# Twenty-four empty instructions ahead of the vector engine's loop in the second layer

**Profile.** How to read it: one execution, slowest core, us unless ns; L and a number is a source line. 1 busy time by engine, 2 the same in 40 slices (tenths; PEclk the granted TensorE clock), 3 DMA queues, 4 the chain that set the end, 5 groups by cost and what they waited for, 6 DMA issues and landing times. The chain is left out here.

```text
span 2872.9 us, 61983 instructions
## 1 busy us (share of the span) xinstructions
PE 2457.7 (86%) x17032; PEld 1571.2 (55%) x17033; DVE 2026.1 (71%) x5677; ACT 1410.4 (49%) x2864; POOL 1300.9 (45%) x2065
## 2 busy tenths in 40 slices
PE   4699999999999958999700289999999999999998
PEld 3577888888788735776500024444444444444444
DVE  4778888888888733333268478877777877777883
ACT  3334444443444313444323157666666666666764
POOL 1356666566666634666667223333333223333321
PEclk9899999999999978999955589999999999999999
DMA  3233232323323325555388222222222222222220
GB/s 124 82 118 82 74 89 71 86 74 80 84 74 88 68 81 122 134 132 137 103 256 270 62 64 77 76 68 72 76 70 73 69 74 73 72 76 68 76 56 18
DMA packets 338969, 262.10 MB, mean 91 GB/s; under 512 B 166848, under 2 KB 300000, under 8 KB 338720
## 3 DMA queue, kind: packets, MB, share of 16 engines
q1 hardware_dynamic: 312736, 219.75, 28.8%
q0 software_dynamic: 26112, 41.13, 4.4%
HBM read 105.46 MB, written 123.83 MB: 80 GB/s over the span
## 5 line engine op out<-in xcount | busy, mean ns | idle before, releaser
L2107 ACT ACTIVATE big<-ps,cst 128x384 int32<-128x384 f32 x1152 | 604.8, 577 | 240.2 <-PE ps L1918 237.8
L2215 DVE TENSOR_REDUCE negmax<-ps 128x1 f32<-128x384 f32 x1152 | 582.1, 547 | 178.5 <-PE ps L1896 131.0
L340 PE MATMUL ps<-ffx,wa_hi 128*128 128x384 f16 x1152 | 378.1, 329 | 8.3 <-DVE h L1148 6.0
L1932 PE MATMUL ps<-big 128*32 128x384 f32 x2304 | 253.8, 513 | 0.4 <-ACT big L2107 0.4
L914 ACT ACTIVATE silu<-ps 128x384 f32<-128x384 f32 x192 | 94.3, 491 | 254.3 <-PE ps L340 254.0
L778 PE MATMUL ps<-wdown,gu 128*128 128x192 f32 x1152 | 203.7, 328 | 1.8 <-DVE pos_odd L1119 1.1
L1439 DVE TENSOR_TENSOR gu<-ps,stacks 128x512 f32<-128x512 f32 x56 | 58.8, 1050 | 199.7 <-PE ps L1316 199.7
L340 PEld LDWEIGHTS ps<-ffx,wa_hi 128*128 128x128 f16 x1152 | 112.4, 98 | 146.3 <-issue 81.6
L778 PEld LDWEIGHTS ps<-wdown,gu 128*128 128x128 f32 x1152 | 189.8, 191 | 2.4 <-issue 1.2
L340 PE MATMUL ps<-ffx,wa_lo 128*128 128x384 f16 x576 | 188.5, 327 | 0.0
L340 PE MATMUL ps<-ffx,wb_hi 128*128 128x384 f16 x576 | 188.3, 327 | 0.0
(11 more groups left out here) (360 smaller groups left out, 6263.8 us busy)
## 6 DMA issues: line engine op xcount, KB each, us to landing
big<-routed_y_scratch SPq DMA_DIRECT2D x32, 576.0 KB, 4.9
h_scratch<-h SPq DMA_DIRECT2D x48, 288.0 KB, 4.3
h2r<-h_scratch SPq DMA_DIRECT2D x32, 288.0 KB, 4.2
base_scratch<-h SPq DMA_DIRECT2D x32, 288.0 KB
big<-base_scratch SPq DMA_DIRECT2D x32, 288.0 KB, 3.1
h_even<-h_scratch SPq DMA_DIRECT2D x32, 288.0 KB, 2.7
parts_scratch<-decay SPq DMA_DIRECT2D x96, 96.0 KB, 1.8
parts_scratch<-qk_min SPq DMA_DIRECT2D x192, 48.0 KB, 2.0
```

Source lines behind the costliest of these rows:

```text
L340: last = nc.tensor.matmul(out_, w, a, start=i == 0, stop=i == len(terms) - 1)
L1932: last = nc.tensor.matmul(ct[k * 32:k * 32 + 32], v1[par_][m][:, at:at + 2 * DH], pT[(4 * s + k) % 12].bitcast(F32), start=m == 0, stop=m ...
L2107: nc.scalar.activation(pT[n % 12], T[n % 2], ACT.Relu, scale=LOG2E * BITS, bias=cst[:, K_QSC:K_QSC + 1]).then_inc(p_ready.sem, 1)
L2215: nc.vector.tensor_reduce(negmax[:, s % NT, h % 2, h // 2:h // 2 + 1], S[n % 2], AX.X, ALU.max, negate=True).then_inc(max_ready.sem, 1)
```

**Old kernel.**

| what | value |
|---|---|
| time, median of 3 runs | 2874.94 us (2873.68 to 2875.36) |
| the profiled execution | 2874.73 us, span 2872.9 us |
| TensorE matmul busy | 2457.7 us (86%) |
| VectorE busy | 2026.1 us (71%), 5677 instructions |
| ScalarE busy | 1410.4 us (49%) |
| GpSimd busy | 1300.9 us (45%) |
| chain that ended last, by engine | TensorE 36%, issue 3%, VectorE 3%, ScalarE 2% |
| mean granted clock of TensorE | 0.935 |

**Task.**

```python
def _L1_attn_ref(x, Wq, bq, Wk, bk, Wv, bv, Wo, bo):
    xq = fake_quant_sym8(x)
    Q = (xq @ Wq + bq).reshape(B, N, H, D).transpose(0, 2, 1, 3)
    ...
    logits = jnp.einsum('bhnd,bhmd->bhnm', Q, K)
    attn = integer_approx_softmax(logits)
    ctx = jnp.einsum('bhnm,bhmd->bhnd', attn, V)
    return ctx @ Wo + bo
...
h = _L0_tok_ref(x)
h = h + _L0_attn_ref(_layernorm(h, axis=-1), ...)
h = h + _L0_ffn_ref(_layernorm(h, axis=-1), ...)
h = h + _L1_attn_ref(_layernorm(h, axis=-1), ...)
h = h + _L1_ffn_ref(_layernorm(h, axis=-1), ...)
```

**Change tried.** A helper `fill` emits n empty instructions, each an increment of a semaphore that nobody waits for. Twenty-four of them are put on VectorE at the start of its code for the second layer, ahead of the wait for the quantisation scale. They are executed once. Nothing in the loop is changed; its instructions lie 24 places further on in VectorE's instruction stream.

```diff
@@ -141,6 +141,11 @@
         def stand(eng):
 
             eng.sem_inc(passed, 1)
+
+        def fill(eng, n):
+
+            for _ in range(n):
+                stand(eng)
 
         def live(b):
 
@@ -2331,6 +2336,7 @@
                             if k == 1 and s == 8 and n3:
                                 quantise(b + 3, 3)
 
+                fill(dve, 24)
                 dve.wait_ge(allmax_ready.sem, allmax_ready.nth(0))
                 nc.vector.tensor_scalar(qscale[:], allmax[:], 1.0 / 127.0, 1e-8, ALU.mult, ALU.max).then_inc(qscale_ready.sem, 1)
                 dve.wait_ge(qscale_ready.sem, qscale_ready.nth(0, 1))
```

**Effect.** Change in run time: -1.4%.

| | before | after |
|---|---|---|
| median | 2874.31 us (2868.86 to 2875.36) | 2832.23 us (2831.23 to 2838.36) |
| ratio | | 0.9862 (95% interval 0.9843 to 0.9881) |
| span of the profiled execution | 2872.9 us | 2829.9 us |
| mean granted clock of TensorE | 0.935 | 0.941 |

The medians are of four runs each, one run of the kernel before more than in its own table. The kernel is 1.4% faster. Five lines have been added ahead of the second layer's helpers, so L2187 of before is L2192 here, L2215 is L2220 and L1896 is L1901; behind the call of `fill` it is six (L2335 is L2341).

What follows compares the result with a forecast made beforehand. TensorE sets the second layer's pace as long as VectorE returns score banks in time; twelve stalls lie on that path. Removing them gives 2874.9 - 40 = 2835 us; the forecast was 2836 us, range 2826 to 2876 us.

Steps and rivals of the forecast that it cites:

- The idle time was a fetch of the loop's own instructions: At the second layer's loop jump back, VectorE's twelve idle stretches, 42.5 us in all, were its sequencer refetching first instructions.
- The size: Second layer's loop: 3.33 us a jump back, from two steps taking 75.27 against 71.94 us; 40 us for twelve.
- The empty instructions are free: The 24 run once, where VectorE waits 7.09 us for GpSimd's maximum anyway, so they count as nothing.
- The way to the other side: At the loop's jump, sequential reading ahead has already overwritten its start; twelve stalls stay, 2875 us; chance within 0.2%: 0.29.
- no effect: Whole kernel's time unchanged within 0.2%, about 2875 us, the twelve loop stalls staying; chance 0.29.
- What the stall costs TensorE: After the loop's jump back, TensorE idles 2.16 us for the score bank, and its next score matmul takes 0.50 us.

**Why the prediction was right, and what it had not seen.**

**The idle time was a fetch of the loop's own instructions: right.** The prediction read VectorE's twelve unexplained idle stretches, 42.5 us in all at the jump back of a loop, as the fetching of the loop's first instructions once more. The traces show it: before, the instruction queue carried 60 packets of 8192 bytes during twelve iterations, and the first instruction at the branch's target started 3.84 us after the branch, the mean of twelve. After the change there were no packets and 0.30 us. This is the main cause of the measured 42 us. That it is the loop's place, and nothing else the empty instructions do, is shown by three kernels: 24 of them behind the loop gave a ratio of 0.9997, 256 ahead of it gave 0.9993, and 240 ahead of it, at the same spot as the 256, gave 0.9849.

**The size: right, from the pace.** The prediction took the cost of a jump from the pace with and without it, 3.33 us, and 40 us for twelve, and added them up to 2835 us. In the loop 39.1 us were saved, and the median was 2832.23 us. The remaining 3 to 4 us of the difference between the medians (42.1 us) or the profiled spans (43.0 us) lie ahead of step 2, partly ahead of the second layer, where the change does nothing; no run here gives them a cause.

**The empty instructions are free: right.** The prediction counted the 24 as nothing, since VectorE waits 7.09 us for GpSimd there anyway. They are 0.093 us each in the trace, 2.2 us together, and they ran within that wait, which is 7.08 us long after the change; 4.0 us of it were left behind the last of them.

**The way to the other side, that reading ahead has overwritten the loop's start by the time of the jump: it did not happen at this place, but does at others.** The prediction couldn't say how long the loop is or which places are good, and nothing in it says why 24 instructions should be enough: with 12 the kernel measured a ratio of 0.9969. That the loop came to lie well is luck as far as the prediction goes; it gave no effect a chance of 0.29. The loop is 276 instructions long. Where it touches four units of 128 instructions, it is fetched anew in every iteration (shifts by 0, 12, 128, 136 and 256, 60 packets each); where it touches three, it stays (24 and 240, none). This rule fits all of these places; the limit between them was not tried more closely than from 19 to 35 instructions ahead of a border. Blocks of 256 instructions, two of which hold the loop, do not fit: with 128 instructions ahead, half such a block, the kernel took 2875.62 us, ratio 1.0001, though either that place or the old one lies within two such blocks. That five packets go out for four units suggests that one unit is read ahead and pushes the first one out; this is an inference, and no run counts the units that are held. The Trainium skill says under "Instruction fetch mechanics" in "Runtime: NRT & Kernel Launch" that the instruction memory of most engines holds 512 instructions, is refilled in blocks of 256, and that a taken branch to outside the current two blocks forces a fetch before execution can go on. The trace agrees on the forced fetch, 3.84 us here; on the unit it differs, since packets of 8192 bytes left about 130 instructions apart and a shift by 128 was as good as none. The measurement decides.

**What the stall costs TensorE: half seen.** The prediction named TensorE's idle 2.16 us and a score matmul of 0.50 us behind it, and its 3.33 us a jump, read from the pace, holds both without parting them. The 0.50 us is TensorE's clock at its lower level (1.2 GHz rather than 2.4 GHz), where the same matmul otherwise took 0.33 us. In the kernel before, an iteration with a late start and the clock kept took 73.8 us, 1.8 us more than the 72.0 us after the change, and the eleven others 75.1 to 76.7 us, with 41.0 us at the lower level in all. Twelve times 1.8 us are 21 us, so that by this estimate the other 18 of the loop's 39 us came from the clock. It rests on one iteration, but 41.0 us at half the clock allow a loss of at most 20.5 us, which is near. With 136 instructions ahead, the late starts of 3.22 us stayed and the clock did not fall in the profiled execution: the twelve iterations took 873.6 us, only 9.5 us more than after the change. TensorE's waits there were shorter too, 1.2 us at most rather than 2.2 us. It is also why half a repair can look like a good one: that kernel measured 0.9911.

**What stays open.** With twelve instructions ahead, the first instruction at the target was late by the same 3.22 us, but the clock did fall, for 44.4 us in all, and the loop took 903.0 us. These loop starts are not alike. With 12, VectorE stopped a second time at the loop's 8th instruction, for 0.7 to 0.95 us in each iteration, and TensorE waited 25 times for a score bank, 19.3 us in all, against 13 times and 13.1 us with 136. In eight of the twelve iterations the clock fell 5.7 to 6.3 us after the branch, which is where TensorE's second wait lies. That the second wait brings it down is likely, and not shown, and why the clock held in the other four iterations isn't shown either. Nor is it shown where the 9 us of the kernel with 12 (ratio 0.9969) lie, since its profiled execution wasn't one of the short ones.

**What to carry to other kernels.**

An engine that idles for "issue" for some microseconds, once per iteration of a hardware loop, may be refetching the loop: count the packets of the instruction queue while the loop runs, and count the loop's instructions with the register ones. Here a loop of 276 was free when it touched three units of 128 and cost 0.8 to 3.3 us an iteration when it touched four, and moving it is a matter of some empty instructions at a place where the engine waits anyway. As code ahead of the loop shifts it again, check the packets after every edit of that engine's program.

**What the hardware showed that was not expected.**

- VectorE's instructions came in packets of 8192 bytes, 128 instructions by the estimate from their spacing, and it is this unit, not one of 256, that fits whether the loop stayed: shifts by 0, 128 and 256 gave ratios of 1, 1.0001 and 0.9993.
- A stall of VectorE costs TensorE twice: once as idle time (up to 2.2 us), and again as a lower granted clock behind it, 41.0 us at 0.5 in eleven stretches, which by estimate made up 18 of the 39 us that the loop gained.
- An empty semaphore increment took 0.093 us of VectorE's time, so that 240 of them, 22 us, ran within 29.9 us of idle time.
